# A decoder block on one core: the waits move onto VectorE's and GpSimd's own operations, and the tasks of a step are put in another order

### What is the reference?

```python
x = x + attn(layernorm(x))            # 16 heads of 16; 34 of 128 query rows, chosen by
                                      # M = max(Q.K_sample) - mean(Q.K_sample), top_k(M, 34),
                                      # get softmax(Q.K/4) @ V; the others get mean(V); then W_o, b_o
x = x + xattn(layernorm(x), ctx)      # relu(x Wq), relu(ctx Wk), relu(ctx Wv), softmax over 16 heads
x = x + ffn(layernorm(x))             # probs = softmax(x gate_w.T + gate_b), top 2 of 8 experts,
                                      # each expert: three 256x256 layers, weighted by probs[..., :2]
```

### Which lines change?

Ten calls of `alone` go from VectorE's and GpSimd's tasks (not from the loop over the experts, and not from the other engines), so that the wait stands at the operation itself. The tasks of a step are called in another order on GpSimd, ScalarE, VectorE and TensorE. No operation is added or taken out, and no wait.

```diff
@@ GpSimd: max_parts (alike in counts, dispatch)
                     ge(pool, f"{k}_mx_turned", t)
-                    alone(pool)
                     pool.tensor_copy(part[0], mx[k][:, :, :]).then_inc(s(f"{k}_parts"), 1)
...
                     ge(pool, f"{k}_parts", 4 * t + 2, 4 * B)
-                    alone(pool)
                     pool.tensor_copy(part[1], mxr[k][:, :, :]).then_inc(s(f"{k}_parts"), 1)
@@ VectorE: top_max (alike in top_taken, moments, gather, gate_choice, selected)
                 ge(dve, "k_taken", j * 5 + r, ANY)
-                alone(dve)
                 dve.max(top8[:, :], mT[r % 2][:, :]).then_inc(s("k_max"), 1)
@@ GpSimd's order
                 if on(tC):
                     unselected()
-                if on(u):
-                    rstd(agl, rsl, "l", u)
-                if on(tA):
-                    sampled_blocks()
-                if on(tC):
-                    residual()
                 if gate:
                     counts()
                 if on(tA):
-                    blocks("b", kT[:, :, 0:L], "a", tA, parity(par, 1))
+                    sampled_blocks()
+                if on(u):
+                    rstd(agl, rsl, "l", u)
+                if on(tC):
+                    residual()
                 if on(u - 4):
                     max_parts("d", u - 4)
+                if on(tA):
+                    blocks("b", kT[:, :, 0:L], "a", tA, parity(par, 1))
                 if on(tC):
                     rstd(agc, rsc, "c", tC)
-                if on(tC):
-                    blocks("d", xkT[:, :, :], "e", tC, pC)
                 if on(u - 5):
                     rstd(agf, rsf, "f", u - 5)
                 if gate:
                     dispatch()
+                if on(tC):
+                    blocks("d", xkT[:, :, :], "e", tC, pC)
@@ ScalarE's order
+                if gate:
+                    gate_exp()
+                if on(tC):
+                    context_T()
                 if on(u - 4):
                     queries_d()
-                if on(tC):
-                    context_T()
                 if on(u - 6):
                     gate_rows_T()
-                if gate:
-                    gate_exp()
...
+                if on(tA):
+                    keys_b()
                 if on(u - 2):
                     max_b_T()
                 if on(u):
                     xn_rows()
-                if on(tA):
-                    keys_b()
...
+                if on(tC):
+                    xn2_T()
+                if on(u - 4):
+                    max_d_T()
                 if on(tG):
                     gate_rows()
-                if on(u - 4):
-                    max_d_T()
-                if on(tC):
-                    xn2_T()
@@ VectorE's order
+                if gate:
+                    gate_shift()
+                if gate:
+                    gate_probs()
                 if topk:
                     top_taken(j, 2)
+                if gate:
+                    gate_choice()
...
-                if gate:
-                    gate_shift()
                 if topk:
                     selected()
-                if gate:
-                    gate_probs()
                 if on(u):
                     x_moments()
                 if topk:
                     selection()
-                if gate:
-                    gate_choice()
                 if on(tC):
                     context_b()
                 if on(u - 4):
                     row_max("d", u - 4)
+                if on(tC):
+                    after_b()
                 if gate:
                     gate_marks()
-                if on(tC):
-                    after_b()
+                if on(tG):
+                    after_d()
                 if gate:
                     gate_places()
-                if on(tG):
-                    after_d()
                 if on(tG):
                     out_moments()
                 if on(tA):
                     sampled()
+                if gate:
+                    gate_slots()
                 if on(u):
                     values_b()
-                if gate:
-                    gate_slots()
@@ TensorE's order
                 if on(tC):
                     turn_ob()
+                if on(tA):
+                    project_keys()
                 if on(u - 2):
                     max_b()
-                if on(tA):
-                    project_keys()
...
+                if on(tC):
+                    out_b()
                 if on(u):
                     turn_rows()
-                if on(tC):
-                    out_b()
```

More of the change, by code:

```diff
@@ L1013, in step @@
                     row_max("d", u - 4)
-                if gate:
-                    gate_marks()
                 if on(tC):
@@ L1018, in step @@
                 if gate:
-                    gate_places()
+                    gate_marks()
                 if on(tG):
                     after_d()
+                if gate:
+                    gate_places()
                 if on(tG):
```

### What does the profiler show before the change?

The page is one execution under the profiler, slowest core; times in us unless marked ns, Lnnn a source line. Parts: engine busy times, 40 slices in busy tenths (PEclk is TensorE's granted clock), DMA queues, the critical chain, the costliest instruction groups (busy, mean ns, idle before and its releaser), DMA issues. The chain is left out here.

```text
span 1797.9 us, 58903 instructions
## 1 busy us (share of the span) xinstructions
PE 1626.4 (90%) x20037; PEld 1374.3 (76%) x20038; DVE 1117.1 (62%) x3122; ACT 901.9 (50%) x1989; POOL 909.0 (51%) x1986
## 2 busy tenths in 40 slices
PE   4799999999999999999999999999863999999997
PEld 3677777777777777777777777777752888888886
DVE  1566777777777777777777777777643444444443
ACT  2355555555555555555555555555431444444443
POOL 2345555555555455555555455555432465555555
PEclk9999999999999999999999999999985999999999
DMA  2001111111111111011111111111034466555553
GB/s 80 17 20 32 38 35 32 32 38 38 41 32 32 38 35 31 32 38 47 32 33 36 34 34 32 36 38 40 23 122 171 79 98 95 89 91 91 95 90 54
DMA packets 73185, 94.30 MB, mean 52 GB/s; under 512 B 13168, under 2 KB 57456, under 8 KB 72944
## 3 DMA queue, kind: packets, MB, share of 16 engines
q0 software_dynamic: 26592, 34.18, 11.1%
q1 hardware_dynamic: 44704, 55.96, 10.7%
q10 hardware_dynamic: 1648, 0.94, 0.2%
HBM read 46.05 MB, written 46.81 MB: 52 GB/s over the span
## 5 line engine op out<-in xcount | busy, mean ns | idle before, releaser
L530 ACT ACTIVATE prT<-sc 128x1024 f32<-128x1024 f32 x128 | 124.1, 1021 | 121.3 <-PE sc L1152 121.3
L506 POOL DMA_INDIRECT out<-kbd,dest x72 | 112.4, 1561 | 111.3 <-DVE kbd L1109 70.7
L786 DVE TENSOR_REDUCE mx<-sc 128x16 f32<-128x2048 f32 x64 | 145.7, 2277 | 33.1 <-PE sc L1132 32.9
L456 POOL DMA_INDIRECT dispatched<-xrow,slot x128 | 127.5, 996 | 75.4 <-DVE slot L892 40.1
L786 DVE TENSOR_REDUCE xmx<-sc 128x16 f32<-128x2048 f32 x64 | 146.7, 2291 | 29.9 <-PE sc L1132 29.9
L530 ACT ACTIVATE xprT<-sc 128x1024 f32<-128x1024 f32 x128 | 124.1, 1021 | 67.0 <-PE sc L1152 61.9
L506 POOL DMA_INDIRECT out<-xkbd,dest x70 | 109.1, 1559 | 87.0 <-issue 51.4
L1470 PE MATMUL bank<-xall,xvh 128*128 x568 | 134.3, 379 | 1.0 <-issue 1.0
L1458 PE MATMUL sc<-vh,w 128*128 128x256 f32 x568 | 134.4, 379 | 0.2 <-DVE vh L1082 0.2
L1470 PEld LDWEIGHTS bank<-xall,xvh 128*128 128x128 f32 x568 | 107.8, 190 | 16.0 <-issue 1.4
L1458 PEld LDWEIGHTS sc<-vh,w 128*128 128x128 f32 x568 | 102.5, 190 | 11.5 <-issue 0.4
(11 more groups left out here) (225 smaller groups left out, 4449.6 us busy)
## 6 DMA issues: line engine op xcount, KB each, us to landing
prT<-dispatched SPq DMA_DIRECT2D x36, 265.0 KB, 2.7
xprT<-dispatched SPq DMA_DIRECT2D x35, 265.0 KB, 2.7
xall<-in_x SPq DMA_DIRECT2D x64, 128.0 KB, 2.2
cin<-in_ctx SPq DMA_DIRECT2D x64, 128.0 KB, 2.1
out<-xall SPq DMA_DIRECT2D x64, 128.0 KB, 1.7
xall<-in_experts SPq DMA_DIRECT2D x8, 770.0 KB, 12.8
dispatched<-padrow SPq DMA_DIRECT2D x9, 265.0 KB, 3.1
dispatched<-xrow,slot POOLq DMA_INDIRECT x128
```

The lines of the kernel that those rows point to most:

```text
L456: pool.indirect_dma_start(rows_d, bass.IndirectOffsetOnAxis(ap=slot[:, j % 2, b, k:k + 1], axis=0), xrow[:, j % 2, b, :], None).then_inc(s ...
L506: pool.indirect_dma_start(out.rearrange("b p n -> (b p) n"), bass.IndirectOffsetOnAxis(ap=dest[:, q, sub:sub + 1], axis=0), y[q][:, sub, : ...
L530: act.activation(prT[k][:, 8 * half:8 * half + 8, :], sc[:, 1024 * half:1024 * half + 1024].rearrange("p (h l) -> p h l", h=H // 2), ACT.E ...
L786: dve.reduce_max(mx[k][:, :, :], sc[:, :].rearrange("p (r j l) -> p r j l", r=4, j=4), AX, negate=True)\
```

### How fast was the old version?

| | before |
|---|---|
| time, median of 3 | 1801.52 us |
| profiled execution: its time / span | 1799.71 us / 1797.9 us |
| TensorE (PE) busy | 1626.4 us, 90% |
| VectorE (DVE) busy | 1117.1 us, 62% |
| ScalarE (ACT) busy | 901.9 us, 50% |
| GpSimd (POOL) busy | 909.0 us, 51% |
| 200 to 1300 us (part of the first part), PE busy | 1020.7 of 1100 us, 28 pairs of steps |
| 1380 to 1798 us (experts), PE busy | 402.4 of 418 us |

### Did it help?

Change in run time: -1.5%.

The changed kernel takes 1774.4 us (median, 1771.78 to 1774.66), against 1801.22 us before: 26.8 us less, a ratio of 0.9853 with a 95% interval from 0.9834 to 0.9871. The forecast was 1764 us with a range of 1735 to 1795 us.

What follows compares the result with a forecast made beforehand. The prediction took TensorE as the limit up to about 1300 us. Savings of 0.9 us at the turn and 0.3 us at the row maximum, 1.2 us a pair times 32, gave 38 us: 1764 us, between 1735 and 1795 us.

Steps and rivals of the forecast that it cites:

- The direction and the cause: Up to about 1300 us TensorE sets the time; filling its waits makes the kernel faster by over 0.3%, chance 0.85.
- The move of the key blocks: On GpSimd, the 1.04 us "d" key blocks behind the four DMAs make the splitting end about 0.5 us later.
- the earlier slots and the missing events: On GpSimd: DMA slots come some 0.4 us earlier, removed events give some 0.1 us at each place.
- the sum of two waits on one chain: On TensorE: 0.9 us saved at the "b" maxima's turn plus 0.3 us at VectorE's row maximum, 1.2 us a pair.
- 0.9 us per pair from the turn: TensorE's 1.40 us wait at the "b" maxima's turn, filled by the key projection: about 0.9 us saved.
- the wait for VectorE's row maximum: TensorE's transposed "d" scores wait 0.41 us per pair; this should mostly go, saving 0.3 us.
- The wait for VectorE's sampled measure of the queries: TensorE's wait of 0.80 us per pair, claimed to stay because its chain keeps its order.
- The strongest way to a slower kernel: Later key blocks and x statistics add TensorE waits, some 1.0 us each beyond savings in both steps: about 1820 us.

### Why was the prediction right, and which of its terms were wrong?

- **The direction and the cause were right.** The prediction took TensorE as the limit of the part that goes through the attentions, and the swap there (the projection of the keys ahead of the turn of the row maxima) as the main gain. The kernel took 1774.4 us after 1801.22 us. The swap alone, put into the kernel before, gave 1770.76 us against 1798.17 us. The changed kernel with this swap undone took 1855.03 us.
- **The main cause of the outcome.** The kernel takes 26.8 us less because TensorE now projects the keys while it would wait for GpSimd's splitting of the row maxima, and because waits on VectorE's and GpSimd's work got shorter without the events. These two parts are worth 51.9 us together (1748.59 against 1800.53 us). One move gives most of that back: GpSimd now builds the key blocks of the cross-attention, 1.05 us long, between the four indirect DMAs and the splitting of the row maxima, for which TensorE waits. That move added alone to the swap and the removed events cost 34.3 us (1782.92 us). Taken back alone from the changed kernel it gained 29.0 us (1745.42 us), and the total wait at the turn from 200 to 1280 us went from 32.3 us in 28 waits to 2.0 us in one.
- **The move of the key blocks was foreseen and its delay was sized right.** The prediction had the splitting end 0.5 us later, from 1.04 us for the blocks less what the earlier slots and the missing events give. It ends 7.90 us behind the "b" scores instead of 7.40 us, and the DMAs start 0.41 us sooner, as estimated; some 0.09 us of this come with the missing events alone.
- **The term that was mis-sized is the sum of two waits on one chain.** The prediction took 0.9 us per pair from the turn and 0.3 us from the wait for VectorE's row maximum ahead of it, together 1.2 us. Measured, the odd step saves 0.66 us up to TensorE's task behind the turn and the projection (the turn of the selection), both included. The time of the turn is set by GpSimd's splitting, so what TensorE saves ahead of it counts for nothing of its own. With only the events taken out, TensorE came to the tasks ahead of the turn 0.30 us sooner in a usual pair, and the turn itself only 0.18 us sooner, as much as the splitting. The 0.9 us was also too high by itself: moving the projection took 1.17 us out of the time behind the turn (1.32 us before, 0.15 us after) and not the whole wait of 1.40 us, and 0.51 us of it went to the later turn.
- **Two small gains were not in the sum, and by luck they make up part of what it had too much.** The wait for VectorE's sampled measure of the queries, which was to stay at 0.80 us per pair, fell to 0.69 us (19.2 us in 28). The "b" scores at the end of the odd step start 0.20 us sooner behind the turn ahead of them. Both also appear with only the events taken out (0.69 us per pair; 0.7 us idle ahead of those scores instead of 4.1 us), because VectorE ends its addition and its statistics sooner. With them an average pair is 0.97 us shorter (39.28 us after 40.25 us), against the 1.2 us of the prediction.
- **The start gave some back.** The first "b" scores come at 35.8 us instead of 31.6 us. Both other kernels with the full new order show 35.1 and 35.8 us, and the four with the old order or one move of it 30.9 to 33.1 us, so it is the new order in the first steps; which of its moves does it was not tried. From the first to the last of these scores 28.5 us are saved, and less the 4.2 us that is 24.3 us, close to the 25.0 us between the two profiled spans and the 26.8 us between the medians.
- **The strongest way to a slower kernel, new waits of 1.0 us that outweigh the saving, did not come about.** Half of its mechanism was real, though: the late blocks cost 1.07 us per pair where they were added alone to the swap and the removed events, in the odd step only, and without the swap the changed kernel was slower than the kernel before (1855.03 against 1798.17 us). That undoing also brought in the fall of TensorE's clock told below, which the prediction did not have.

### What carries over to other kernels?

Before tasks are moved on the limiting engine, follow each of its waits back to the engine that sets it, and look at what the same change puts in front of that producer: here 1.05 us of work that nobody needed yet (the "d" scores that use the blocks come a step later) cost 1.07 us in every pair of steps. Two waits in a row on the limiting engine don't add up while the later one is set by another engine: of 0.30 us saved ahead of the turn, 0.12 us were waited again there. And try a found order one move at a time: the order of the whole change took 1774.4 us, and with one move taken back 1745.42 us.

### What did the runs show of the hardware?

**An event between a wait and its operation cost about 0.1 us.** On GpSimd the idle time ahead of the second cast of the splitting is 9.0 us in 54 in the kernel before and 3.5 us in 54 with only the events taken out:

```profile
L445 POOL CAST mxp<-mxr 128x16 bf16<-128x16 f32 x54 | 10.6, 196 | 9.0 <-POOL mxr L442 9.0
```

```profile
L442 POOL CAST mxp<-mxr 128x16 bf16<-128x16 f32 x54 | 10.7, 198 | 3.5
```

**VectorE's slow operation moved with GpSimd's.** The addition of two tiles of SBUF into x took 989 ns in the kernel before, beside the key blocks, and 424 ns after, when they no longer met. A copy of 32x2 values, 157 ns before, now falls beside the late blocks and takes 1081 ns. The addition beside the blocks before, then the copy beside them after:

```profile
802.97 1.04 POOL L385 TENSOR_TENSOR xkbd<-xkT,hpair 128x512 f32<-128x512 f32 x1
803.38 0.92 DVE L970 TENSOR_TENSOR xall<-xatt,xall 128x256 f32<-128x256 f32 x1
```

```profile
800.62 1.10 DVE L893 COPY top<-top 32x2 f32<-32x2 f32 x1
800.64 1.05 POOL L385 TENSOR_TENSOR xkbd<-xkT,hpair 128x512 f32<-128x512 f32 x1
```

Groups of VectorE, before and then after (busy us, mean ns, idle):

```profile
L970 DVE TENSOR_TENSOR xall<-xatt,xall 128x256 f32<-128x256 f32 x54 | 53.4, 989 | 1.9
L902 DVE COPY top<-top 32x2 f32<-32x2 f32 x27 | 4.2, 157 | 0.9
```

```profile
L893 DVE COPY top<-top 32x2 f32<-32x2 f32 x28 | 30.3, 1081 | 1.0
L960 DVE TENSOR_TENSOR xall<-xatt,xall 128x256 f32<-128x256 f32 x55 | 23.3, 424 | 1.9
```

The Trainium skill, "SBUF — State Buffer", section "Who interferes with whom", says that a VectorE instruction with two inputs in SBUF contends with a GpSimd instruction that reads SBUF, and that copies can contend as well; the 989 and 1081 ns agree with it. The slow copy did not hold TensorE up: the selection that is made from it is ready at 802.35 us, and the turn of the row maxima comes only at 802.86 us. What the slow addition cost was not tried by itself.

**TensorE's clock fell behind most waits of about 2.15 us.** In the changed kernel with the swap undone, the granted clock was 1.00 during a wait of 2.43 us and 0.50, the level of 1.2 GHz, for some 3.5 us behind it. Its other waits at this turn are mostly 2.14 to 2.17 us long, and during or behind most of them the clock fell too, once (turn at 259.95 us) for some 7 us; in six of 27 pairs it stayed at 1.00 behind waits of 1.98 to 2.15 us. So the length of the wait alone does not tell which. Shorter waits went both ways: with only the events taken out, the clock fell once behind a wait of 1.85 us, and with the swap, no events and the late key blocks once behind one of 1.69 us, while in the kernel before it stayed at 1.00 behind one of 1.67 us. From 200 to 1150 us no wait at this turn in the other kernels is over 1.65 us, and the clock did not fall there. That made a slow order slower: 80.6 us in place of the 34 us that the longer waits give at full clock. The Trainium skill, "TensorE: Matmul & The Clock Gate", section "What's actually happening", says that the clock has only two levels; the stretches at 1.00 and 0.50 agree with it.
